# A graph layer on one core: GpSimd's two node-stage instructions over one or two groups at a time

**Profile.** How to read it: one execution, slowest core, us unless ns; L and a number is a source line. 1 busy time by engine, 2 the same in 40 slices (tenths; PEclk the granted TensorE clock), 3 DMA queues, 4 the chain that set the end, 5 groups by cost and what they waited for, 6 DMA issues and landing times. The chain is left out here.

```text
span 1569.3 us, 28908 instructions
## 1 busy us (share of the span) xinstructions
PE 1271.9 (81%) x8524; PEld 1122.5 (72%) x8524; DVE 932.0 (59%) x4681; ACT 816.3 (52%) x1877; POOL 1288.7 (82%) x1052
## 2 busy tenths in 40 slices
PE   6999999999999677667777676777866829888884
PEld 5888888888888666666666666666765717777774
DVE  4777777777777444344444444444444508999998
ACT  3666666666666334333343333333333404888896
POOL 7777888888887788788887888888887769999997
PEclk9999999999999888888898888888787959999997
DMA  9993444444444444444444444445444557999984
GB/s 370 382 376 85 68 66 68 67 68 67 68 67 66 66 58 60 55 61 65 60 58 63 65 78 75 59 67 83 76 68 73 84 121 309 388 400 395 402 332 181
DMA packets 116153, 220.57 MB, mean 141 GB/s; under 512 B 17408, under 2 KB 77232, under 8 KB 112672
## 3 DMA queue, kind: packets, MB, share of 16 engines
q0 software_dynamic: 75072, 64.51, 30.2%
q1 hardware_dynamic: 29520, 136.82, 22.4%
q10 hardware_dynamic: 11408, 17.39, 4.2%
HBM read 121.34 MB, written 97.32 MB: 139 GB/s over the span
## 5 line engine op out<-in xcount | busy, mean ns | idle before, releaser
L340 POOL DMA_INDIRECT acc<-shared,row_sb x391 | 623.9, 1596 | 139.2 <-issue 104.7
L730 DVE TENSOR_TENSOR shared<-FPT,shared 128x192 f32<-128x192 f32 x196 | 70.1, 358 | 492.7 <-ACT shared L594 491.3
L493 PE MATMUL XTZ<-constants_sb,x_shared 128*128 128x128 f32 x588 | 120.2, 319 | 204.9 <-DMA x_shared<-x_odd,src_sb 204.6
L327 POOL DMA_INDIRECT x_shared<-xa,src_sb x196 | 200.0, 1020 | 60.1 <-issue 42.1
L327 POOL DMA_INDIRECT x_shared<-x_odd,src_sb x195 | 197.4, 1013 | 59.4 <-issue 36.9
L493 PEld LDWEIGHTS XTZ<-constants_sb,x_shared 128*128 128x128 f32 x588 | 67.7, 154 | 233.3 <-DMA x_shared<-x_odd,src_sb 216.9
L602 ACT COPY shared<-XTZ 128x384 f32<-128x384 f32 x196 | 93.7, 478 | 261.5 <-PE XTZ L493 261.1
L452 PE MATMUL OC<-constants_sb,shared 128*128 128x193 f32 x784 | 225.7, 373 | 0.0
L435 PE MATMUL OC<-shared 128*128 128x161 f32 x784 | 197.2, 336 | 2.8 <-ACT shared L566 2.1
L566 ACT ACTIVATE shared<-OC,is_last 128x161 f32<-128x161 f32 x392 | 155.0, 395 | 69.1 <-PE OC L439 31.0
L439 PE MATMUL OC<-shared 128*128 128x161 f32 x782 | 187.9, 325 | 0.0
(11 more groups left out here) (92 smaller groups left out, 2697.5 us busy)
## 6 DMA issues: line engine op xcount, KB each, us to landing
acc<-xnt_zeros SPq DMA_DIRECT2D x50, 644.0 KB, 6.6
out<-shared SPq DMA_DIRECT2D x97, 320.0 KB, 10.1
shared<-acc SPq DMA_DIRECT2D x13, 2254.0 KB, 16.1
x_shared<-xa SPq DMA_DIRECT2D x12, 2254.0 KB, 11.1
dstrow_sb<-dst_rows ACTq DMA_DIRECT2D x49, 288.0 KB, 3.8
acc<-shared,row_sb POOLq DMA_INDIRECT x391
x_shared<-x_last SPq DMA_DIRECT2D x13, 448.0 KB, 11.5
x_shared<-xa SPq DMA_DIRECT2D x14, 322.0 KB, 3.2
```

The lines of the kernel that those rows point to most:

```text
L327: pool.indirect_dma_start(out=x_sb[:, slot, j * ROWA:(j + 1) * ROWA], out_offset=None, in_=(xa, x_odd)[j], in_offset=bass.IndirectOffsetOn ...
L340: pool.indirect_dma_start(out=acc, out_offset=bass.IndirectOffsetOnAxis(ap=row_sb[:, t:t + 1], axis=0), in_=comb_sb[:, k % RING, j, :], in ...
L493: last = nc.tensor.transpose(XT[:, b * P:(b + 1) * P], x_sb[:, x_slot(a), column:column + P], ident_sb[:, :])
```

**Starting point.**

| | before |
|---|---|
| median of three | 1568.81 us |
| span of the profiled execution | 1569.3 us |
| first and last `add_x` (L395) start | 1294.4, 1547.7 us |
| busy in 1350 to 1500 us: GpSimd, VectorE, ScalarE, TensorE | 148.8, 138.8, 133.1, 131.3 us of 150 |
| DMA share in that stretch, rate | 1.00, 395 to 403 GB/s |
| VectorE L888, 1300 to 1569 us, idle before it: for a store's buffer; for GpSimd L395 | 10.6 us in 9 waits; 4.5 us in 5 |
| GpSimd in front of L395, 1300 to 1569 us | 0 us idle |

**Computes.**

```python
# N = 50000 nodes of 160 values, E = 50000 edges
conv   = ...                          # gather, weigh, segment_sum over edges, linear map
scfeat = ...                          # linear map of the node's own values
angle  = 0.1 * (mid_s @ lin3_w) * (1.0 / np.sqrt(96.0)) * node_attr
y = jnp.cos(angle) * scfeat + jnp.sin(angle) * conv
out = layernorm(x + y)
```

**Patch.**

`PIECES` cuts the 98 groups into pieces of one or two groups; `conv_times_sine` and `add_x` each handle one piece per instruction, and the semaphores `times_sine` and `x_added` count pieces. Batch 0 has single groups; batch 1 has pieces of 1, 2, 2; a batch of seven 1, 2, 2, 2; the last batch 1, 2, 2, 1, 1. That makes 40 pairs and 18 singles.

```diff
--- before.py
+++ after.py
@@ -44,6 +44,14 @@
     return list(zip(starts, sizes))
 
 
+def pieces_of(count, single, short_end):
+
+    sizes = [1] * count if single else [1] * (count % 2) + [2] * (count // 2)
+    if short_end and sizes[-1] == 2:
+        sizes[-1:] = [1, 1]
+    return [(sum(sizes[:n]), size) for n, size in enumerate(sizes)]
+
+
 def wait(eng, sem, count):
 
     if count > 0:
@@ -60,6 +68,9 @@
     BATCHES = batches_of(NG, [2, BATCH - 2], [])
     NB = len(BATCHES)
     LOAD_OF = [(b, i) for b, (_, count) in enumerate(BATCHES) for i in range(count)]
+    PIECES = [(g + at, size) for b, (g, count) in enumerate(BATCHES)
+              for at, size in pieces_of(count, b < 1, b == NB - 1)]
+    PIECE_OF = [n for n, (_, size) in enumerate(PIECES) for _ in range(size)]
     STATS = batches_of(NG, [], [4, BATCH - 4])
     NK = len(STATS)
     STAT_OF = [(k, i) for k, (_, count) in enumerate(STATS) for i in range(count)]
@@ -261,7 +272,7 @@
                                      ).then_inc(xn_in[b], 16)
                 else:
                     over, groups = BATCHES[b - LOADED]
-                    sp.wait_ge(x_added, over + groups)
+                    sp.wait_ge(x_added, PIECE_OF[over + groups - 1] + 1)
                     sp.wait_ge(xnt_ready, over + groups)
                     sp.wait_ge(triga_done, b - LOADED + 1)
                     sp.dma_start(xn_sb[:, b % LOADED, 0:count * G, :], batch_rows(xa, b)).then_inc(xn_in[b % LOADED], 16)
@@ -372,26 +383,28 @@
                 if b >= 2:
                     over, groups = BATCHES[b - 2]
                     pool.wait_ge(y_done, over + groups)
-                    pool.wait_ge(times_sine, over + groups)
+                    pool.wait_ge(times_sine, PIECE_OF[over + groups - 1] + 1)
                 attr = xn_sb[:, b % LOADED, 0:n, 0]
                 for h in range(2):
                     last = pool.tensor_tensor(out=trig_a[:, b % 2, h, 0:n], in0=trig[:, b % 2, h, 0:n], in1=attr, op=ALU.mult)
                 last.then_inc(triga_done, 1)
 
-            def conv_times_sine(g):
+            def conv_times_sine(n):
+                g, size = PIECES[n]
                 b, i = LOAD_OF[g]
-                rows = slice(i * G, (i + 1) * G)
+                rows = slice(i * G, (i + size) * G)
                 if i == 0:
                     pool.wait_ge(triga_done, b + 1)
                 cs = cs_sb[:, b % LOADED, rows, 0:ROW]
-                sine = trig_a[:, b % 2, 1, rows].rearrange("p (g o) -> p g o", o=1).to_broadcast([P, G, ROW])
+                sine = trig_a[:, b % 2, 1, rows].rearrange("p (g o) -> p g o", o=1).to_broadcast([P, size * G, ROW])
                 pool.tensor_tensor(out=cs, in0=cs, in1=sine, op=ALU.mult).then_inc(times_sine, 1)
 
-            def add_x(g):
+            def add_x(n):
+                g, size = PIECES[n]
                 b, i = LOAD_OF[g]
-                rows = slice(i * G, (i + 1) * G)
+                rows = slice(i * G, (i + size) * G)
                 cs = cs_sb[:, b % LOADED, rows, 0:ROW]
-                pool.wait_ge(times_sine, g + 1)
+                pool.wait_ge(times_sine, n + 1)
                 pool.tensor_tensor(out=cs, in0=cs, in1=xn_sb[:, b % LOADED, rows, 1:ROWA], op=ALU.add).then_inc(x_added, 1)
 
             def normalize_tail(g):
@@ -407,14 +420,14 @@
             scale_trig(0)
             conv_times_sine(0)
             multiply_angle(1)
-            for g in range(NG):
+            for n, (g, size) in enumerate(PIECES):
                 b, i = LOAD_OF[g]
-                if g + 1 < NG:
-                    if LOAD_OF[g + 1][1] == 0:
+                if n + 1 < len(PIECES):
+                    if LOAD_OF[g + size][1] == 0:
                         scale_trig(b + 1)
-                    conv_times_sine(g + 1)
-                add_x(g)
-                if i == 1 and 1 <= b < NB - 1:
+                    conv_times_sine(n + 1)
+                add_x(n)
+                if i <= 1 < i + size and 1 <= b < NB - 1:
                     multiply_angle(b + 1)
             for g in range(TAIL_FIRST, NG):
                 normalize_tail(g)
@@ -880,7 +893,7 @@
                 n = i * G + j
                 if j == 0:
                     dve.wait_ge(sc_ready, g + 1)
-                    dve.wait_ge(x_added, g + 1)
+                    dve.wait_ge(x_added, PIECE_OF[g] + 1)
                     if i == 0:
                         dve.wait_ge(triga_done, b + 1)
                     if g >= Y_RING:
```

**After the run.** Slower: a run takes 2.0% more time than it did.

| | before | after |
|---|---|---|
| median | 1568.81 us | 1599.95 us (1596.06 to 1603.58) |
| ratio to before, 95% interval | | 1.0195 (1.0179 to 1.0211) |
| span of the profiled execution | 1569.3 us | 1594.2 us |
| first `scale_trig` to the end of the span | 278.4 us | 307.5 us |
| busy in 1350 to 1500 us: GpSimd, VectorE, ScalarE, TensorE | 148.8, 138.8, 133.1, 131.3 of 150 | 130.1, 129.3, 123.3, 123.9 of 150 |

The change makes the kernel 31 us slower. Every engine is less busy, and so is the DMA: nothing is overloaded, something waits.

The account below looks back on a forecast made before the run. The prediction took a 19.7 us loop through GpSimd, VectorE and ScalarE to set the node stage's period. Eleven periods (+15 us), batch 1 (about 4) and the last batch (about 2) gave +20 or so on 1568.8: 1589 us, range 1577 to 1596.

Parts of the forecast that it names:

- GpSimd's steady work looks like the bound, but the order of the hand-overs decides: Node stage: GpSimd busy without a gap, 18.23 us a batch of seven; VectorE, ScalarE and DMA each 89% busy or more.
- A pair saves about 0.2 us on the product and as much on the addition, 1.1 us a batch: GpSimd, node stage: pair of products 2.22 us against 2.42, additions 2.37 against 2.56; six pairs of instructions save about 1.1.
- The loop through GpSimd, VectorE and ScalarE is 19.7 us: Node stage: GpSimd 12.2 us, VectorE 6.7, ScalarE 0.6, hand-overs about 0.2; about 15.5 before, now it sets the period.
- Eleven periods at +1.4 us are 15: Node stage: 11 periods set by the 19.7 us loop instead of GpSimd's 18.2 add 15 us.
- Batch 1 starts the loop about 4 late, and the last batch's group 1 comes about 2 late: Node stage's start and end: groups 3 and 4 of batch 1 ready together cost about 4 us, last batch about 2.
- 1589 us, at most 1596: Whole kernel: predicted time 1589 us, range 1577 to 1596, against 1568.8 before; chance of slower 0.89.
- If VectorE reached the angle steps without waiting, each batch would shrink to VectorE's 17.7 us, and the kernel to 1562 us: Node stage, strongest way to the other side: GpSimd's saving counts, giving about 1562 us; chance of faster 0.06.

**Why the forecast had the right mechanism and too small a time.**

The change, by which GpSimd handles two groups in one instruction, made the kernel 31 us slower (1599.95 against 1568.81 us), because a loop of dependences through three engines grew from under to over the pace of the node stage. GpSimd starts a batch when ScalarE has its sines, works off seven steps, among them the addition of the last pair of the batch before and the product of groups 3-4, and only then has groups 1-2 ready; VectorE needs group 1 before it gets to group 2, where it computes the angles of the next batch; from them ScalarE makes the sines that GpSimd waits for. The loop takes 19.99 us, and GpSimd passed a batch in 18.23 us before.

The cause was shown by edits. With all 40 pairs kept and each addition put ahead of the next product, the kernel took 1570.75 us beside 1569.45 for the kernel before; with all pairs kept and the angle chain two groups earlier, 1570.56. With only the pair of groups 5-6 of each batch undone the period was 18.87 us on average, where the loop's sum gave 18.85, and the time 1582.19. With only the pair of groups 1-2 undone, which leaves as many pairs, the period fell to 17.97 us in the best batches and the time was 1578.46.

Point by point:

- *GpSimd's steady work looks like the bound, but the order of the hand-overs decides.* Right. GpSimd was without a gap before and waited 2.57 us a batch after.
- *A pair saves about 0.2 us on the product and as much on the addition, 1.1 us a batch.* The mechanism was right, the size too large. The pair of products takes 2.28 us from start to start and the pair of additions 2.41, against 2.42 and 2.56 for two singles: 0.85 us a batch. The kernel with all pairs and the angle chain two groups earlier shows it: 17.38 us a batch where GpSimd waits for nothing, against 18.23. By duration an element costs (2322 - 1253) / 640 = 1.67 ns in the product and (2459 - 1320) / 640 = 1.78 ns in the addition.
- *The loop through GpSimd, VectorE and ScalarE is 19.7 us.* It was 19.99: GpSimd's part is 12.57 us with the hand-over to VectorE, not 12.2 plus about 0.1. VectorE's 6.7 and ScalarE's 0.6 came out as read. Over 11 periods this is 3 us.
- *Eleven periods at +1.4 us are 15.* This is the step that failed, a term of the sum that was too small: the eleven grew by 21.8 us, 1.98 each, where 1.4 each gives 15.4. The longer loop is 3 of the 6.4 us that were missed. The other 3.3 are three long periods, 0.6, 1.3 and 1.3 us over the rest. In each TensorE stood idle for 1.8 us while VectorE waited for GpSimd, and its granted clock fell to 0.50, in two of them by the first products after the idle time and in the shortest only behind those products. ScalarE waits for TensorE's transposes ahead of the sines, and that way had only some 0.2 us of slack in a common period (transposes late by 1.57 us made the sines 1.34 us late), so a delay of TensorE went into the period almost in full; the forecast's sum left no room for one. That the clock makes the long periods is read from the trace: all three have a drop and none of the eight others has. No run took the drops away alone, though the kernel with only the pair 5-6 undone, where GpSimd waited 1.16 us a batch, had neither a drop in its periods from 1330 us on nor a long one.
- *Batch 1 starts the loop about 4 late, and the last batch's group 1 comes about 2 late.* Close in size: 4.5 and 2.9 us. The 4.5 are 2.6 up to batch 2 and 1.9 in a twelfth period of the loop, which the forecast did not count as one. The end stayed 2.9 us longer than before with all pairs and the angle chain earlier (42.5 against 39.6 us), and not with each addition ahead of the next product (39.7).
- *1589 us, at most 1596.* Measured 1599.95. The node stage of the profiled executions accounts for 29.1 of the 31.1 us; the other 2 were not followed up. The executions of after spread over 7.5 us, those of before over 6.5, and the unchanged part ahead of the node stage alone differs by some 9 us between profiled executions.
- *If VectorE reached the angle steps without waiting, each batch would shrink to VectorE's 17.7 us, and the kernel to 1562 us.* The two kernels in which the loop is shorter, with the angle chain earlier or with each addition ahead of the next product, took 1571. No row gives 17.7 us; VectorE worked for 17.4 us in a period of the kernel after. This was not the floor: with the chain earlier the first periods took 17.38 us, but GpSimd then waited 9.9 us for loads and VectorE 10.1 us for store buffers, at a DMA share of 1.00 to 1.02. With the additions first VectorE waited 11.2 us for store buffers, and GpSimd 5.3 us in five waits for the sines. What 0.85 us a batch on GpSimd could bring was not to be had in either kernel.

**What to carry to other kernels.**

Before making a producer's steps coarser, write down in order what stands between its input and the item that its own next input depends on, through every engine, and compare that sum with the period; each instruction in the way counts at its new length, those for other items too. When such a sum exceeds the period the loop is the period: busy shares fall on all engines and a releaser's name may point elsewhere. Move the feedback's source earlier or change the producer's order before giving up the coarser steps, and first ask whether the saving can reach the end at all.

**What the runs showed of the hardware.**

In the kernel after, TensorE's granted clock fell to 0.50 after 1.81 to 1.83 us of idle time in three periods and stayed at 1.00 after 1.81 to 1.91 us in eight others, so the same wait costs nothing or 0.6 to 1.3 us. At the lower clock the eight products of a group took 2.22 instead of 1.32 us. In the kernel with each addition ahead of the next product a drop to 0.52 followed an idle time of 1.58 us. The Trainium skill (TensorE: Matmul & The Clock Gate, Part 1) has two states, 1.2 and 2.4 GHz, with the lower one as the default that activity releases; this trace agrees, with 0.50 and 1.00 and only mixtures of them in the windows.

GpSimd's cost of an instruction with two operands is mostly in its elements: 1253 ns for 640 elements a partition and 2322 for 1280 leave 184 ns that doubling saves by duration. From start to start it saves 0.14 us. The Trainium skill (GPSIMD Engine Reference, section 3.1) measures about 2.6 cycles an element for such an instruction, which at its 1.2 GHz would be an estimate of 2.2 ns; the 1.67 and 1.78 ns here are less, and the measurement decides.
